# Opening order, half of the first values loaded first, a second home for turned rows and a last tile in halves

## The diff under test

The first values are loaded in two halves of the columns, the second after the tables. ScalarE loads a table set first, then works out tanh, then the first sums; it rounds the table and the values before it normalizes the first queries, and TensorE takes the first value products before the query spectra. The calls of all engines are put in another order, most of it in the first ten units; in the full iterations the odd value products stand ahead of the rounded feed-forward products. Row tile 14 has its turned rows in a part of V instead of xT. The last tile's addition and store are done in two halves.

```diff
-        V = sb("V", [P, 2, 4, HALF])
+        V, V_r = whole_and_split("V", [P, 2, 4, HALF])
...
-        xT_hi, xT_lo = xT[:, 0, :, :], xT[:, 1, :, :]
+
+        xT_last = V_r[:, 0, :, :].rearrange("p c n -> p (c n)").rearrange("p (s k n) -> p s k n", s=2, n=P)
         gbias = sb("gbias", [P, D])
...
+        def turned(j):
+            return (xT_last if j == 2 * BATCH - 2 else xT)[:, 0, :, :]
+
+        def turned_rest(j):
+            return (xT_last if j == 2 * BATCH - 2 else xT)[:, 1, :, :]
...
-                sp.dma_start(vt[:, :, :], ctx_kv[b]).then_inc(ld_v[b], 16)
+                if b == 0:
+
+                    sp.dma_start(vt[:, :, 0:HALF], ctx_kv[0][:, :, 0:HALF]).then_inc(ld_v[0], 16)
+                else:
+                    sp.dma_start(vt[:, :, :], ctx_kv[b]).then_inc(ld_v[b], 16)
...
             def store(j):
                 b, r = j // 2, j % 2
+                if j == 2 * BATCH - 1:
+                    sp.wait_ge(half_added, 1)
+                    sp.dma_start(out[b, r][:, 0:HALF], x_tile(b, r)[:, 0:HALF]).then_inc(half_out, 16)
+                    sp.wait_ge(f_evac, j + 1)
+                    sp.dma_start(out[b, r][:, HALF:D], x_tile(b, r)[:, HALF:D]).then_inc(st_out[b][r], 16)
+                    return
...
             sp.dma_start(vtab_room[:, 0:ONES + P], value_table).then_inc(ld_vtab, 16)
+            sp.dma_start(vt[:, :, HALF:D], ctx_kv[0][:, :, HALF:D]).then_inc(ld_half, 16)
...
-            load_queries(3)
             after_weights(2)
             load_values(3)
...
                 pe.wait_ge(ft_lo, j + 1)
                 for q in range(2):
                     for k in range(KD):
-                        last = mm(fo_ps[:, q, :], xT_lo[:, k, :], w_hi[:, k, q * HALF:(q + 1) * HALF],
+                        last = mm(fo_ps[:, q, :], turned_rest(j)[:, k, :], w_hi[:, k, q * HALF:(q + 1) * HALF],
                                   start=False, stop=(k == KD - 1))
+                    if q == 0 and j == 2 * BATCH - 1:
+                        last.then_inc(half_full, 1)
                 last.then_inc(f_full, 1)
 
+            even_values(0)
             query_spectra(0)
-            even_values(0)
+            odd_values(0, ve_evac, 1)
             prepare_weights(0)
...
             odd_values(4, ve_evac, 5)
-            prepare_weights(14)
             prepare_weights(15)
             outputs(2, vo_evac, 5)
+            turn_weights(3, p2o_done, 6)
             scores(4, qp_done, 10)
+            even_weights(3, wf_done, 4)
             turn_rows(0, corr_done, 10)
...
             odd_weights(3, p2e_done, 8)
+            odd_values(5, ve_evac, 6)
             ffn_rounded(0)
-            odd_values(5, ve_evac, 6)
...
+            for k in range(5, 12):
                 even_weights(k, wf_done, k + 1)
                 turn_rows(k - 3, corr_done, 2 * (k + 2))
                 even_values(k + 2, x1_step, 3 * k)
                 odd_weights(k, p2e_done, 2 * (k + 1))
                 query_spectra(k + 2, ft_lo, k - 2)
+                odd_values(k + 2, ve_evac, k + 3)
                 ffn_rounded(k - 3)
-                odd_values(k + 2, ve_evac, k + 3)
...
+            def gates():
+                act.wait_ge(ld_g, 32)
+                nc.scalar.activation(g_t[:, :], g_t[:, :], ACT.Tanh).then_inc(g_ready, 1)
+                act.preload_act_table_set("natural_log_exp_and_others")
+                act.wait_ge(g_ready, 1)
...
-                if j > 0:
+                if j == 2 * BATCH - 1:
+                    act.wait_ge(f_full, j - 1)
+                elif 0 < j < 2 * BATCH - 2:
                     act.wait_ge(f_full, j)
...
-            act.wait_ge(ld_g, 32)
-            nc.scalar.activation(g_t[:, :], g_t[:, :], ACT.Tanh).then_inc(g_ready, 1)
             act.preload_act_table_set("natural_log_exp_and_others")
-            act.wait_ge(g_ready, 1)
-
+
+            gates()
             first_sum()
             first_squares()
-            normalize_queries(0)
             round_table()
             round_values(0)
-            normalize_queries(1)
+            normalize_queries(0)
             copy_even_values(0)
+            copy_scores(0)
+            round_values(1)
             prepare_weights(0)
             copy_odd_values(0)
...
+                if j == 2 * BATCH - 1:
+
+                    dve.wait_ge(half_full, 1)
+                    tt(rows[:, 0:HALF], rows[:, 0:HALF], fo_ps[:, 0, :], ALU.add).then_inc(half_added, 1)
+                    dve.wait_ge(f_full, j + 1)
+                    tt(rows[:, HALF:D], rows[:, HALF:D], fo_ps[:, 1, :], ALU.add).then_inc(f_evac, 1)
+                    return
...
             first_stats()
             fold_values(0)
-            fold_queries(0)
             rest_of_table()
             rest_of_values(0)
+            fold_queries(0)
             expert_weights()
             score_products(0)
             score_sums(0)
+            fold_values(1)
             prepare_weights(0)
-            fold_values(1)
             unfold_scores(0)
...
```

More of the change, by code:

```diff
@@ L127, in build @@
         first_step = sem("first_step")
+        ld_half = sem("ld_half")
+        half_full, half_added, half_out = (sem(n) for n in ("half_full", "half_added", "half_out"))
         vl2_done, kv_fold, kv_hi, kv_lo = (sem(n) for n in ("vl2_done", "kv_fold", "kv_hi", "kv_lo"))
@@ L207, in _ @@
             load_values(2)
-            load_queries(3)
             after_weights(2)
             load_values(3)
[L211 to L226, removed]
-                store(k)
+            load_queries(3)
+            for k in range(0, 8):
+                store(k)
+                if k % 2 == 0:
+                    load_queries((k + 8) // 2)
+                    load_values((k + 8) // 2)
+            store(8)
+            store(9)
+            store(10)
+            store(11)
+            store(12)
+            store(13)
+            store(14)
             store(15)
+            sp.wait_ge(half_out, 16)
             for b in range(BATCH):
@@ L353, in ffn_rounded @@
                         for q in range(2):
-                            mm(fo_ps[:, q, :], xT_hi[:, k, :], wt[:, k, q * HALF:(q + 1) * HALF],
+                            mm(fo_ps[:, q, :], turned(j)[:, k, :], wt[:, k, q * HALF:(q + 1) * HALF],
                                start=(k == 0 and wt is w_hi), stop=False)
@@ L418, in _ @@
             odd_weights(3, p2e_done, 8)
+            odd_values(5, ve_evac, 6)
             ffn_rounded(0)
-            odd_values(5, ve_evac, 6)
-            scores(5, qp_done, 12)
             outputs(3, vo_evac, 6)
             turn_weights(4, p2o_done, 8)
+            scores(5, qp_done, 12)
+            even_weights(4, wf_done, 5)
             ffn_rest(0)
-            for k in range(4, 11):
+            even_values(6, x1_step, 12)
+            turn_rows(1, corr_done, 12)
+            odd_weights(4, p2e_done, 10)
+            odd_values(6, ve_evac, 7)
+            ffn_rounded(1)
+            query_spectra(6, ft_lo, 2)
+            outputs(4, vo_evac, 7)
+            scores(6, qp_done, 14)
+            turn_weights(5, p2o_done, 10)
+            ffn_rest(1)
+            for k in range(5, 12):
                 even_weights(k, wf_done, k + 1)
@@ L456, in _ @@
             outputs(12, vo_evac, 15)
+            ffn_rest(9)
             turn_weights(13, p2o_done, 26)
@@ L643, in round_rows @@
                 act.wait_ge(ft_full, j + 1)
-                if j > 0:
+                if j == 2 * BATCH - 1:
+                    act.wait_ge(f_full, j - 1)
+                elif 0 < j < 2 * BATCH - 2:
                     act.wait_ge(f_full, j)
-                nc.scalar.activation(xT_hi[:, :, :].rearrange("p (f k) n -> p f (k n)", f=2), tq_ps[:, :, :],
+                nc.scalar.activation(turned(j).rearrange("p (f k) n -> p f (k n)", f=2), tq_ps[:, :, :],
                                      ACT.Copy).then_inc(ft_hi, 1)
@@ L666, in _ @@
             copy_even_values(0)
+            copy_scores(0)
+            round_values(1)
             prepare_weights(0)
             copy_odd_values(0)
-            copy_scores(0)
-            round_values(1)
+            normalize_queries(1)
+            prepare_weights(1)
+            copy_even_values(1)
+            double_last(1)
+            top_softmax(0)
+            all_exps(0)
             row_sums(1)
-            copy_even_values(1)
-            top_softmax(0)
+            copy_scores(1)
@@ L674, in _ @@
             row_squares(1)
-            all_exps(0)
-            copy_scores(1)
+            round_values(2)
+            copy_weights(0)
             normalize_queries(2)
[L678 to L681, removed]
             prepare_weights(2)
             prepare_weights(3)
+            copy_odd_values(1)
+            top_softmax(1)
+            normalize_queries(3)
+            constant_term(0)
             prepare_weights(4)
-            round_values(2)
@@ L686, in _ @@
-            top_softmax(1)
-            constant_term(0)
```

(273 more changed lines are left out.)

165 lines of the change are left out of this document (38 added, 127 removed).

## The program it belongs to

```python
def attention(Q, K, V):                      # per batch, 8 heads of 128 columns
    corr = ifft(fft(q, axis=2) * conj(fft(k, axis=2))).real
    w, idx = top_k(corr, 11)                 # over the 256 lags
    w = softmax(w)
    out = sum(w_i * v[min(idx_i + pos, L - 1)] for i in range(11))

def ffn(x, W, b, A, B, probs):
    return x @ W.T + b + einsum(x, A, probs, B)   # 16 experts of rank 16

x = x + tanh(g_xattn) * attention(layernorm(x), ctx, ctx)   # x, ctx: (8, 256, 1024)
x = x + tanh(g_ffn) * ffn(layernorm(x), W, b, A, B, probs)
```

## Baseline

| | us |
|---|---|
| median of 3 runs | 510.67 (509.52 to 511.95) |
| the profiled execution | 512.31, span 510.5 |
| TensorE / DVE / ScalarE / GpSimd busy | 480.0 / 406.1 / 293.4 / 324.7 |
| TensorE busy, 34 to 100 us | 58.93 of 66 (DVE 60.42) |
| TensorE busy, 100 to 170 us | 60.16 of 70 (DVE 58.74) |
| TensorE busy, 250 to 330 and 330 to 410 us | 80.00 and 79.67 of 80 |
| TensorE busy, 485 to 510.5 us | 19.59 of 25.5 |

### Its profile

The page is one execution under the profiler, slowest core; times in us unless marked ns, Lnnn a source line. Parts: engine busy times, 40 slices in busy tenths (PEclk is TensorE's granted clock), DMA queues, the critical chain, the costliest instruction groups (busy, mean ns, idle before and its releaser), DMA issues.

```text
span 510.5 us, 5956 instructions
## 1 busy us (share of the span) xinstructions
PE 480.0 (94%) x1914; PEld 322.2 (63%) x1914; DVE 406.1 (80%) x705; ACT 293.4 (57%) x592; POOL 324.7 (64%) x244
## 2 busy tenths in 40 slices
PE   8787999884999999999999999999999999999996
PEld 3345454543576767667667767676767667766774
DVE  1599999897689989897989898989898888658210
ACT  4458866577835756595759394939766615520200
POOL 0315879798569794968787879696969751410400
PEclk9898999998799999999999999999999999999999
DMA  7993203107000432024302070206101101011111
GB/s 252 408 379 124 82 0 125 43 40 247 1 0 20 146 121 86 0 83 156 134 1 84 21 268 1 82 2 247 42 31 53 53 31 42 0 42 42 42 41 42
DMA packets 11087, 46.13 MB, mean 90 GB/s; under 512 B 1712, under 2 KB 1712, under 8 KB 9136
## 3 DMA queue, kind: packets, MB, share of 16 engines
q1 hardware_dynamic: 10496, 45.75, 24.0%
q10 hardware_dynamic: 560, 0.00, 0.1%
HBM read 37.36 MB, written 8.39 MB: 90 GB/s over the span
## 4 chain that ended last, share of the span: by engine, by line
PE 76%; POOL 7%; DVE 6%; ACT 5%; DMA 3%; issue 3%; SPq 0%; ACTq 0%; DVEq 0%; POOLq 0%
PE fo_ps L354 22%; PE fo_ps L361 10%; PE vo_ps L333 5%; PE vo_ps L334 5%; PE tq_ps L266 5%; PE tq_ps L307 4%; PE xw_ps L316 3%; PE xw_ps L321 3%; PE xw_ps L326 2%; PE xw_ps L327 2%; PE xw_ps L322 2%; PE tq_ps L341 2%; PE fo_ps L255 2%; DMA pairs<-in_g_ffn 1%; POOL KV_r L1289 1%
## 5 line engine op out<-in xcount | busy, mean ns | idle before, releaser
L354 PE MATMUL fo_ps<-w_hi,xT_r 128*128 128x512 f32 x256 | 85.2, 414 | 2.2 <-ACT xT_r L646 2.2
L354 PE MATMUL fo_ps<-w_lo_r,xT_r 128*128 128x512 f32 x256 | 80.4, 395 | 0.0
L361 PE MATMUL fo_ps<-w_hi,xT_r 128*128 128x512 f32 x256 | 64.3, 403 | 0.0
L354 PEld LDWEIGHTS fo_ps<-w_hi,xT_r 128*128 128x128 f32 x256 | 47.9, 188 | 18.9 <-issue 5.3
L1312 POOL TENSOR_TENSOR WX<-WX 128x1024 f32<-128x1024 f32 x13 | 31.3, 2408 | 41.7 <-DVE WX L976 41.7
L354 PEld LDWEIGHTS fo_ps<-w_lo_r,xT_r 128*128 128x128 f32 x256 | 48.1, 188 | 11.7
L361 PEld LDWEIGHTS fo_ps<-w_hi,xT_r 128*128 128x128 f32 x256 | 47.3, 188 | 11.9 <-issue 1.4
L1306 POOL TENSOR_TENSOR prob<-left 128x512 f32<-128x512 f32 x32 | 40.1, 1273 | 16.7 <-DVE left L958 16.7
L1295 POOL TENSOR_TENSOR xr<-xr,gbias 128x1024 f32<-128x1024 f32 x16 | 38.1, 2382 | 18.5 <-ACT xhat L639 18.5
L1289 POOL TENSOR_TENSOR KV_r<-KV,KV_r 128x1024 fp32r<-128x1024 f32 x15 | 35.7, 2380 | 18.6 <-ACT KV_r L563 18.6
L1023 DVE TENSOR_TENSOR xr<-xr,fo_ps 128x1024 f32<-128x1024 f32 x16 | 19.4, 1215 | 33.3 <-PE fo_ps L361 33.3
(11 more groups left out here) (134 smaller groups left out, 1192.7 us busy)
## 6 DMA issues: line engine op xcount, KB each, us to landing
vt<-in_ctx SPq DMA_DIRECT2D x8, 1024.0 KB, 6.7
xr<-in_x SPq DMA_DIRECT2D x16, 512.0 KB, 3.5
out<-xr SPq DMA_DIRECT2D x16, 512.0 KB, 2.8
xq_sb<-in_xq SPq DMA_DIRECT2D x7, 1024.0 KB, 5.7
vl<-in_v_last SPq DMA_DIRECT2D x8, 512.0 KB, 4.5
w_lo<-in_W SPq DMA_DIRECT2D x8, 512.0 KB, 13.7
xq_sb<-in_xq SPq DMA_DIRECT2D x2, 512.0 KB, 6.2
xr<-in_B SPq DMA_DIRECT2D x1, 1024.0 KB, 13.0
```

What stands on the lines that cost most here:

```text
L354: mm(fo_ps[:, q, :], xT_hi[:, k, :], wt[:, k, q * HALF:(q + 1) * HALF], start=(k == 0 and wt is w_hi), stop=False)
L361: last = mm(fo_ps[:, q, :], xT_lo[:, k, :], w_hi[:, k, q * HALF:(q + 1) * HALF], start=False, stop=(k == KD - 1))
```

## A guess before measuring

The prediction took TensorE to bound most of the kernel, with gains only in opening, ramp and end: 510.7 - 2.5 - 2.5 - 1 = 504.7, say 505 us, between 499 and 511.

## On the chip

The kernel now needs 1.9% more time.

The changed kernel takes 519.96 us (median of 4 runs, 518.32 to 521.93) against 510.1 us beside it: a ratio of 1.0192, 95% interval 1.0143 to 1.024. It is 9.9 us slower, and 505 us was forecast. The profiled execution took 520.21 us, with a span of 518.4 us.

A forecast was written before the change was run, and what follows sets the result against it.

The forecast's parts named there:

- The full iterations have nothing to collect: From 250 to 410 us TensorE idles only 0.33 of 160 us, so reordering there was to gain nothing.
- The opening gains 2.5 us: Kernel start: folding half-loaded values sooner and rounding before normalization bring first score products from 24.26 to about 21.5 us: -2.5 us.
- The ramp gains 2.5 us: 34 to 190 us: turning and transforming unit 3's weights fills about half of TensorE's 6.56 us wait: -2.5 us.
- The strongest way to slower: Odd value products wait about 1.2 us in seven full iterations, second queries' late load holds back weights: 514 us; slower 0.15.
- The end gains 1 us: Behind the last tile: the 1.22 us addition becomes a half one of about 0.7, half the store behind it: about -1 us.
- The second home for turned rows gains nothing: Transposes still stand behind the previous tile's products, so the 1.11 us wait stays: no gain counted.
- tanh stays ahead of the first sums: In the opening the code still runs tanh ahead of the first sum, so nothing was counted for that.

## Afterwards

### Why the prediction was wrong

The main cause: the change put the normalization of the first batch's second half of queries late in ScalarE's list (from 29.48 us on instead of 17.73), and the load of the second queries waits for it in SyncE's one list. Behind that load stood half of W and the second values, and SyncE issued nothing from 11.3 to 31.0 us; then all of it went out at once, the values last. With only that load moved behind the second values the kernel took 511.75 us instead of 519.96, a ratio to the kernel before of 1.0039 instead of 1.0192. The late values had stopped ScalarE for 8.8 us, GpSimd for 11.2 us and TensorE for 6.1 us, with TensorE's granted clock at 0.74 of full speed over 34 to 60 us (0.93 before).

The lateness bites because the change also asks for these values sooner. The values were taken at 43.40 us by ScalarE's doubling and at 46.81 us by GpSimd's folds, as soon as they had landed; in the kernel before these calls ran at 46.32 and 48.88 us, behind the first unit's exponentials and weights. Moving ScalarE's doubling alone back behind the exponentials did not help (522.15 us): GpSimd stands in line for the same load. The Trainium skill, page "PSUM — Partial Sum Buffer", section "Engine vs sequencer instructions", says that "ScalarE/VectorE/GpSimdE queues are strict FIFO". The trace agrees: in that run GpSimd folds the first weights only at 51.17 us, after the folds of values that waited 11.10 us. Both calls moved back together were not tried.

Point by point:

- *The full iterations have nothing to collect, as TensorE is busy there.* That nothing could be gained there does not mean that nothing could be lost, and the sum, which counted no change for this stretch, failed there. In the change an iteration (one unit and one row tile on TensorE) takes 27.18 us instead of 26.60, and 0.52 us of that is the way from the output products to the turning of the next weights, 1.38 instead of 0.86 us, with a wait for GpSimd's fold of these weights, which now stands behind four folds of values. From row tile 1 to row tile 15 the loss is 6.2 us; with the load moved it is 6.4, so it is a second loss of its own. What makes it stays open in part: the wait is read from the trace, but putting GpSimd's folds back in the old order made the whole slower (527.52 us), because ScalarE's changed list then waited for the folds of values.
- *The opening gains 2.5 us, by half of the first values and an earlier rounding.* The mechanism was right and the size too small: the first fold starts at 10.93 instead of 12.16 us and the first score products at 20.77 instead of 24.26, 3.5 us sooner. The late loads then swallowed this gain.
- *The ramp gains 2.5 us, since weights are turned ahead of the first turned rows.* The wait of 6.56 us there did go, and the turned rows take 1.07 instead of 1.94 us. But this step counted the ramp as if all its loads came when they did before, and this is the step that failed most: instead of a gain, a hole of 6.1 us opened at 45 us, and TensorE came 3.2 us later than before to the last part of row tile 1's feed-forward products (185.28 instead of 182.10 us). With the load moved it came there 1.95 us earlier than before, less than half of the 5 us that opening and ramp were to give together.
- *The strongest way to slower: odd value products wait for ScalarE's copy in the full iterations, and the second queries' late load holds back the weights; 514 us.* The hold-up was there and was the main cause, but what came too late were the values, not the weights: no wait listed in the trace is for a load of W. I left it to this rival instead of giving it a term in the sum. The wait for the copy did not come: in the full iterations from tile 2 to 8 TensorE's only listed wait is that for GpSimd. The wait for the copy made up 8.4 us of this rival's price (7 times 1.2), so it is mainly luck that 514 lies nearer to the outcome than 505.
- *The end gains 1 us.* It gave 1.5: from the last part of the last tile's feed-forward products to the end it is 8.7 us before and 7.2 after. The last addition takes 0.69 instead of 1.22 us, and half of the store is out before it.
- *The second home for turned rows gains nothing, and tanh stays ahead of the first sums.* Both right: the 1.11 us wait is in the last two tiles as before, and the first sum starts at 9.64 us (9.79 before).

### What to carry to other kernels

When a call is moved later in one engine's list, look up which load waits for it, read everything behind that load in the issuing engine's list as late too, and look up which calls take that data and where they stand; move the load, not only the calls. Lists of several engines that fit one another can't be judged by the place of one call: the old order of GpSimd's folds of weights and values cost the changed kernel 7.6 us more, and the new order cost the old kernel 37.8 us. An engine that is 100% busy bounds what can be gained, but a loop through the others can still become the pace-setter when their order changes.

### What I had not expected of the hardware

GpSimd's and DVE's instructions stretch one another in the full iterations. In the kernel after, the first of GpSimd's four folds of values, once with DVE idle and once while DVE works on QX and left:

```profile
205.87 1.30 POOL L1280 TENSOR_TENSOR KV<-vt 128x512 f32<-128x512 f32 x1
...
231.13 1.74 POOL L1280 TENSOR_TENSOR KV<-vt 128x512 f32<-128x512 f32 x1
```

The same fold takes 1.30 us in one iteration and 1.74 in the next. At 285.47 to 291.64 us the four folds of a unit take 6.17 us instead of 4.28 (205.87 to 210.15), and the DVE sum of QX that lies beside them 1.78 instead of 0.68 us. DVE's score products, which take one input from PSUM, do not stretch: they take 1.21 us beside GpSimd's product sums (201.06 us) and 1.23 with GpSimd idle (20.77 us). The Trainium skill, page "SBUF — State Buffer", section "Who interferes with whom", says that a DVE instruction with two inputs in SBUF contends with a GpSimd instruction that reads SBUF, and one with at most one such input outside the two-port modes does not. The trace agrees on both. In the kernel before the four folds lie beside DVE's search for the largest values and take 4.3 us (287.28 to 291.60), so the stretch of 1.9 us is new with the change, and it lies on the chain that ended last. How much of the longer iteration it makes was not tried.

TensorE's granted clock was down before the 6.1 us hole began. It is 1.00 from 36 to 42 us, in which TensorE idles 2.11 us up to 41.96, and 0.50, the lower of its two levels, from 43 us on, one microsecond into the next products. It stays there through the hole and the products behind it, up to 56.6 us: the turned weights at 54.66 us take 1.91 us where they take 1.09 at a clock of 1.00 (129.93 us). Over 58 to 60 us it is 1.00 again.
